# Issuing the copies of the normalised rows to the first table ahead of the other transfers of step 0

### What is the reference?

```python
# x: (8, 2048, 256) float32, adj: (8, 2048, 2048) int32
h = jnp.maximum(_layernorm(x), 0.0)
# layer 0: the first 25 neighbours in order of their index
scores = jnp.where(adj != 0, -jnp.arange(N), -inf)
vals, idx = jax.lax.top_k(scores, 25)
feats = jnp.where(valid[..., None], h[idx], -inf)      # gathered per graph
agg = feats.max(axis=2)                                # and 0.0 where degree <= 25
x = x + relu(concat([h, agg], -1) @ W0 + b0)
# layer 1: attention over the neighbours
wh = jnp.maximum(_layernorm(x), 0.0) @ W1
e = leaky_relu((wh @ a1)[:, :, None] + (wh @ a2)[:, None, :], 0.2)
attention = softmax(where(adj > 0, e, NEG_BIG), axis=2)
x = x + attention @ wh
```

### What was edited?

The call of `first_transfers()` in step 0 moves from behind SyncE's other transfers of that step to ahead of them. The function is unchanged, as are the other engines' programs.

```diff
             def step(k, slot, stages):
                 nrm, upd, mask, mul = k + NORM_LEAD, k - UPDATE_LAG, k - MASK_LAG, k - MULTIPLY_LAG
+                if at(k, 0):
+                    first_transfers()
                 if at(k, 1):
                     graph_stored(0)
                     for q in range(4):
                         load_quarter(q, 0)
                 if "b" in stages:
                     sp.wait_ge(nbr_made, k + 2)
                     sp.dma_start(adj_pick[:], tile_rows(adj_rows, k + 2)).then_inc(adj_pick_loaded, 16)
...
                 if "n" in stages:
                     if not at(k, 0, 1):
                         wait(sp, h_made, nrm - 1)
                     sp.dma_start(x_norm[:, slot, :], tile_rows(x_rows, nrm)).then_inc(x_norm_loaded[slot], 16)
...
-                if at(k, 0):
-                    first_transfers()
                 if at(k, 1):
                     second_transfers()
```

### Where does the old version spend its time?

One profiled execution on the slowest core, in us unless ns is written; L12 is line 12 of the kernel. 1 busy time (PEld: TensorE's weight loads), 2 busy tenths in 40 slices (PEclk: granted clock), 3 DMA queues, 4 the chain that ended last, 5 costly groups with the idle time before them and its releaser, 6 DMA issues. The chain is left out here.

```text
span 4087.3 us, 67140 instructions
## 1 busy us (share of the span) xinstructions
PE 3307.7 (81%) x18323; PEld 2606.7 (64%) x18436; DVE 3304.6 (81%) x10200; ACT 1914.8 (47%) x2544; POOL 2922.3 (71%) x3105
## 2 busy tenths in 40 slices
PE   3565578888888888888888888888888888888889
PEld 2444456666666666666676666766666666666667
DVE  6877788878888889888888888888888888887755
ACT  3222235454554545545455444554454554445356
POOL 5777777777777777777777777777777777777700
PEclk9767689999999999999999999999999999999999
DMA  7545666667666776667766676666766667666533
GB/s 253 172 155 160 176 211 206 206 198 219 219 205 204 198 229 213 206 205 196 230 212 205 204 196 231 212 205 201 226 206 211 204 198 215 198 201 186 162 112 110
DMA packets 331379, 812.55 MB, mean 199 GB/s; under 512 B 67940, under 2 KB 199783, under 8 KB 298215
## 3 DMA queue, kind: packets, MB, share of 16 engines
q0 software_dynamic: 147456, 402.85, 35.1%
q1 hardware_dynamic: 131078, 359.98, 24.9%
q10 hardware_dynamic: 52704, 48.00, 3.5%
HBM read 756.02 MB, written 54.53 MB: 198 GB/s over the span
## 5 line engine op out<-in xcount | busy, mean ns | idle before, releaser
L449 POOL DMA_INDIRECT rows<-table,picks x2688 | 2549.8, 949 | 818.9 <-issue 817.6
L1037 PE MATMUL pt_ps<-gather_h,one_hot 128*128 128x256 f32 x4096 | 960.9, 395 | 38.5 <-DVE one_hot L565 38.4
L962 PE MATMUL att_ps<-wh,prob_t 128*128 128x257 f32 (+1 forms) x4096 | 983.0, 383 | 4.5 <-ACT prob_t L847 3.7
L551 DVE TENSOR_TENSOR update_ps<-update_ps,rows 128x256 f32<-128x256 f32 x2816 | 963.8, 417 | 0.0
L1037 PEld LDWEIGHTS pt_ps<-gather_h,one_hot 128*128 128x128 f32 x4096 | 798.7, 198 | 200.4 <-issue 63.7
L962 PEld LDWEIGHTS att_ps<-wh,prob_t 128*128 128x128 f32 x4096 | 750.7, 193 | 99.5 <-ACT prob_t L847 7.9
L449 POOL DMA_INDIRECT rows<-first_table,picks x384 | 364.4, 949 | 148.2 <-issue 116.4
L924 PE MATMUL nbr_ps<-ident_b,nbr_sign 128*128 128x128 bf16 x2048 | 177.1, 236 | 359.9 <-ACT nbr_sign L795 333.9
L924 PEld LDWEIGHTS nbr_ps<-ident_b,nbr_sign 128*128 128x128 bf16 x2048 | 138.7, 105 | 409.0 <-issue 222.2
L884 ACT ACTIVATE h<-x,ln_shift,ln_scale 128x256 f32<-128x256 f32 x128 | 76.8, 600 | 679.6 <-DVE ln_shift L759 679.6
L1030 PE MATMUL update_ps<-w_sb,ha_t 128*128 128x256 f32 x1024 | 308.0, 453 | 89.0 <-ACT ha_t L879 89.0
(11 more groups left out here) (107 smaller groups left out, 4363.9 us busy)
## 6 DMA issues: line engine op xcount, KB each, us to landing
adj_pick<-adj SPq DMA_DIRECT2D x128, 1024.0 KB
adj_att<-adj SPq DMA_DIRECT2D x128, 1024.0 KB, 5.2
rows<-table,picks POOLq DMA_INDIRECT x2688
x_upd<-x SPq DMA_DIRECT2D x128, 128.0 KB, 5.3
x_rows<-x ACTq DMA_DIRECT2D x128, 128.0 KB
x_att<-x_rows SPq DMA_DIRECT2D x128, 128.0 KB
out<-result ACTq DMA_DIRECT2D x128, 128.0 KB
gather_h<-table SPq DMA_DIRECT2D x28, 512.0 KB, 6.0
```

The source lines that it names most:

```text
L449: pool.indirect_dma_start(out=rows[:, slot, i * CH:(i + 1) * CH], out_offset=None, in_=first_table if "f" in stages else table, in_offset= ...
L551: written[i % 2] = done(dve.tensor_tensor(half, half, place, ALU.max))
L962: last = pe.matmul(att_ps[:, 0:CH + 1], prob_t[:, q, j, :], wh[:, bass.ds(place, 1), :], start=node_tile == 0, stop=node_tile == TILES_PER ...
L1037: last = pe.matmul(row_ps, one_hot[:, node_tile, :], gather_h[:, node_tile, :], start=node_tile == 0, stop=node_tile == TILES_PER_GRAPH - 1)
```

### How fast was the old version?

| | |
|---|---|
| median of 3 runs | 4090.09 us (4089.39 to 4091.35) |
| the profiled execution's own time | 4089.43 us |
| its span | 4087.3 us |
| mean granted TensorE clock | 0.924 |
| TensorE matmul busy | 3307.7 us (81%) |
| VectorE busy | 3304.6 us (81%) |
| GpSimd busy | 2922.3 us (71%) |
| ScalarE busy | 1914.8 us (47%) |
| DMA | 812.55 MB, mean 199 GB/s |

### What was expected?

GpSimd's issue of gathers was taken to set the time, so a first gather 11.7 us earlier, with no work added, gave 4090.1 - 11.7 = 4078.4 us, with a range of 4076.0 to 4083.5 us.

### What happened to the run time?

About level: a run takes 0.26% less time than it did.

The change makes the kernel a little faster: 4080.19 us (median of 11 runs, 4077.58 to 4081.65) against 4089.42 us for the kernel before in the same comparison (11 runs, 4087.9 to 4093.49). The ratio is 0.9974, with a 95% interval of 0.9966 to 0.9983; times 4089.42 us that is 10.6 us less (7 to 14 us), while the medians differ by 9.2 us.

A forecast was written before the change was run, and what follows sets the result against it.

The forecast's parts named there:

- What bounds the kernel: GpSimd's issue of 24 indirect gathers for each of 128 tiles, at a pitch of 1.25 us from 41.68 to 3890.45 us.
- Where the earlier start comes from: SyncE's 16 copies follow their rows instead of starting at 31.21 us behind tile 1's sign; first gather 11.7 us earlier.
- 2.3 us behind the end of the copies' issue: Ahead of the first gather: copies' issue ends at about 27.5 us, data has landed 2.3 us later, at 29.8 us.
- When the first gather starts: GpSimd's first gather was to start near 30.0 us, 11.7 us earlier than before.
- The copies' side of it: 16th row ready at 26.9 us, its copy's issue ended at about 27.5 us, data landed at 29.8 us.
- The adjacency of tile 2: SyncE's load after tile 1's sign should lose nothing: the four weight loads end at about 29.6 us, as that wait ends.
- 12 us of room: Estimated room before the next tile's gathers, due at about 60 us, if a late tile 2 delays tile 1's picks.
- All behind the last gather moves along: Some 196 us after the last gather hang on the last tiles, so an earlier first gather should move all of it.
- The time: Whole kernel: 4090.1 - 11.7 = 4078.4 us, range 4076.0 to 4083.5 us; 0.86 chance of faster by over 0.2%.
- The term of the picks: VectorE's picks of tile 0 come at 29.65 us, which hardly adds to the first gather's start near 30.0 us.

### Why was the prediction right?

The main cause of the measured outcome is the earlier start of GpSimd's chain of gathers: 41.68 us before, 30.68 us after, 11.00 us, from which a gain of 10.6 us (7 to 14 us) is left by the ratio and 9.2 us by the medians. That the time follows this start and nothing else that moved is shown by two runs: with GpSimd alone held back until 42.00 us and every transfer of SyncE left early, the kernel took 4091.83 us, no faster than before; with the first gather at 65.38 us it took 4114.92 us. The kernels side by side, all in us; the changed kernel's time is taken against 4089.42 us, measured with it, and the others' against 4090.52 us, measured with them:

| kernel | first gather | against before | time against before |
|---|---|---|---|
| before | 41.68 | 0 | 0 |
| changed | 30.68 | -11.0 | -9.2 |
| wait kept, two loads behind the copies | 40.43 | -1.25 | -1.4 |
| changed, picks of tile 0 named 2 us earlier (one run) | 30.02 | -11.7 | -10.4 |
| changed, gathers held back by 7 memsets | 42.00 | +0.3 | +1.3 |
| changed, gathers held back by 21 memsets | 65.38 | +23.7 | +24.4 |

Point by point:

- **What bounds the kernel** (GpSimd's issue of gathers, at a pitch of 1.25 us from the first to the last): right. The chain of 3072 gathers took 3848.8 us before and 3849.1 us after, from the first to the last, and GpSimd's longest wait within it is 0.3 us in both.
- **Where the earlier start comes from** (the copies no longer stand behind SyncE's wait for the sign of tile 1): right. The wait was worth 9.75 us, and the two loads in front of the copies 1.25 us, as the kernel shows in which the wait stayed ahead of the copies and only the loads went behind them: its first gather started at 40.43 us and it took 4089.12 us against 4090.52 us. The first gather was also forecast 2.3 us behind the end of the copies' issue, as before, and that held where nothing came later: 2.31 us before, 2.34 us with the wait kept, 2.33 us with the picks made earlier. The Trainium skill, page "DMA: Bandwidth & Descriptors", section "Latency and other measured facts", puts the fixed cost of a DMA at about 2 us. The copies landed 1.7 to 2.3 us after their start in the changed kernel, so the trace agrees.
- **When the first gather starts** (30.0 us, with the picks, done at 29.65 us, hardly adding): here the sum was off, by 0.7 us. The copies' side of it was right: with the picks made 2 us earlier the gather started at 30.02 us. The term that was mis-sized is the picks'. They were done at 29.64 us, and the gather started 1.04 us after them, at 30.68 us, where the prediction let it start 0.35 us after them. It made the shift 11.0 us and not 11.7 us. The 2.3 us that the prediction counted behind the copies held such a start too. The next two blocks show the last two copies, in the kernel before and in the one with the wait kept (duration of their issue in ns, start of the first and of the last in us, then the time from issue to landing):

```profile
L320 SPq DMA_DIRECT2D first_table<-rows x2: 447/450/452, 38.4 to 38.9; - x2
DMA to landing us min/median/max: 1.9/1.9/1.9
```

```profile
L320 SPq DMA_DIRECT2D first_table<-rows x2: 449/450/451, 37.1 to 37.6; - x2
DMA to landing us min/median/max: 1.8/1.9/1.9
```

  The last copy was issued at 38.9 us and landed 1.9 us later, at 40.8 us, and the gather started at 41.68 us: 0.9 us after its last condition. With the wait kept it is 37.6 + 1.9 = 39.5 us and 40.43 us, again 0.9 us. So a first gather here started 0.9 to 1.0 us after whatever came last, copies or picks. In the changed kernel the last copy landed at about 28.9 us (27.1 + 1.8 us), 0.7 us ahead of the picks.
- **The adjacency of tile 2** (should lose nothing at its issue; the table's reload beside it may delay the picks of tile 1, within 12 us of room): it was issued at 29.69 us, as said, but arrived later: ScalarE began the sign of tile 2 at 38.21 us, against 34.66 us before. With the gathers held back until 42.00 us it still began at 37.62 us, so most of the delay does not come from the gathers; the weight loads (1 MB) just ahead of the adjacency and the table's reload (2 MB) beside it were not told apart. The picks of tile 1 were named at 52.53 us and the first gather that needs them ran at 61.05 us, 8.5 us later, behind an idle time of 0.30 us. So less room was left than the forecast 12 us, and nothing was lost.
- **All behind the last gather moves along** (some 196 us): right in the mechanism. In the two profiled executions this stretch took 196.85 and 198.32 us, and in those of the four other kernels 197.18 to 198.26 us. Of the 1.5 us between the two, 1.2 us lie between VectorE's last maximum of the gathered rows and the score step that waits for the last update, where TensorE's clock stayed at 0.50 for 20 us after the change and came back to 0.84 and 0.87 in two stretches before. All six traces fall into these two cases: with the clock partly back this part took 23.0 to 23.1 us (the kernel before, the one with 21 memsets, the one with the early picks), at 0.50 throughout it took 24.2 us (the changed kernel, the one with the wait kept, the one with 7 memsets). Each case holds one kernel with late copies and two with early ones, so nothing ties the 1.2 us to the change. Why the clock came back in one execution and not in another stays open.
- **The time**: 4078.4 us was forecast, from 4090.09 us, and 4080.19 us measured. The kernel before was itself 0.7 us lower in this comparison (4089.42 us), from where the forecast shift gives 4077.7 us; so 2.5 us are to be accounted for. The term of the picks is 0.7 us of them. The other 1.8 us are smaller than the interval of the measurement (a gain of 7 to 14 us). In the two profiled executions they are 0.3 us within the chain of gathers and 1.5 us behind it. The chain alone took between 3847.0 us (wait kept) and 3854.2 us (7 memsets) from one profiled execution to another. That the forecast missed by 1.8 us and not by 2.5 us is luck of the lower base.

What stays open is what the 0.9 to 1.0 us ahead of the first gather consist of. In the kernel with the seven memsets GpSimd's first memset starts at 29.97 us, 0.23 us after the picks' end (29.51 + 0.23 = 29.74 us), so GpSimd itself learns of the picks quickly; and there the first gather starts 0.29 us after the last memset. So not every gather pays it, and what makes it up was not tried.

### What carries over to other kernels?

Here one engine works through a chain nearly without waits from its first gather to near the end, and a microsecond in front of that gather was a microsecond of the kernel, for starts from 30.68 us to 65.38 us. In such a kernel, look for what the engine's first wait hangs on, and for anything that stands in front of that in an in-order queue, above all a wait that has nothing to do with it. Moving such a transfer ahead is worth the distance to the next condition of the same wait and no more; here the picks were done 12 us in front of the old start, and with the 1.04 us that the gather took to follow them the gain was 11 us. Work that runs ahead of the chain on other engines was worth nothing by itself, as the kernel with the early transfers and the late gathers shows.

### What did the runs show of the hardware?

- The first gather started 1.04 us after VectorE's picks were done where these were its last condition, and 0.9 us after the last copy had landed where that was (in the kernel before and with the wait kept). A memset of GpSimd at the same place started 0.23 us after the picks, and a gather right behind a memset 0.29 us after that.
- The chain of 3072 gathers, all of the same size, took 3847.0 to 3854.2 us in six profiled executions. The busy time of its gathers was between 2912.4 and 2919.2 us, so most of that difference is in the gathers themselves, whose single durations reach 1.87 us where the median is 0.946 us.
- TensorE's granted clock, after an idle time of about 5 us near the end, stayed at 0.50 for 20 us in three executions and was partly back (stretches of 5 us at 0.79 to 0.87) within that time in the three others, with nearly the same work; from VectorE's last maximum of the gathered rows to the score step that waits for the last update it took 24.2 us in the first three and 23.0 to 23.1 us in the others. The Trainium skill, page "TensorE: Matmul & The Clock Gate", section "The HAM clock gate (the "warmup" mystery)", has the clock at 1.2 or 2.4 GHz by how busy the engine was, and the start of the faster level as varying from run to run. The traces agree with that: 0.50 after the idle time in all six, and a different return.
